# Gathers of a graph layer read decoded records directly, in turns written out, each gather after the landing of the one two places ahead

## What was changed

`gather_stage` and its copies go. GpSimd and VectorE read each tile's record in `records`, at a constant place, and the loops over turns on GpSimd, VectorE, TensorE, ScalarE and SyncE are written out in full. The waits for a copy become waits for the part of `records` that holds the set (`part_of`). The four semaphores that counted a set's four landings become sixteen, one for each tile of the ring. TensorE waits for each tile before its multiplication and not for the whole set before the first one. New in front of each gather, but for the first two, is a wait until the gather two places ahead has landed (`landed`). The wait for TensorE to be done with set k - 4 stays.

```diff
@@ -39,15 +39,6 @@
 
     def reach(self, mark):
         self.eng.wait_ge(self.sem, mark)
-
-    def enter(self, turn, per_turn):
-
-        self.before, self.per_turn = self.count, per_turn
-        self.base, self.count = turn * per_turn + self.before, 0
-
-    def leave(self, turns):
-        assert self.count == self.per_turn, (self.count, self.per_turn)
-        self.base, self.count = 0, self.before + turns * self.per_turn
 
 
...
@@ -380,8 +370,7 @@
         s_qn = sem("s_qn")
         s_mix = sem("s_mix")
         s_mix_added = sem("s_mix_added")
-        s_list = [sem(f"s_list{i}") for i in range(2)]
-        s_message = [sem(f"s_message{i}") for i in range(SETS)]
+        s_message = [[sem(f"s_message{i}_{j}") for j in range(SET)] for i in range(SETS)]
...
@@ -428,6 +417,9 @@
         block = whole.enter_context(nc.Block())
         LISTED = [64 * len(range(i, K, 4)) for i in range(4)]
         PARTS = [(0, 1), (1, 5), (5, 9), (9, RSEG)]
+
+        def part_of(k):
+            return 1 + sum(b * P <= k * SET for a, b in PARTS)
         x_full = x[0:(NB - 1) * P, :].rearrange("(b p) c -> p b c", p=P)
         x_pairs = x[0:(NB - 2) * P, :].rearrange("(g u p) c -> g p u c", u=2, p=P)
...
@@ -516,11 +508,6 @@
                 sp.wait_ge(s_h_out[slot], STORED[slot])
             sp.dma_start(bias_in[:, 0, :], gnn_b.partition_broadcast(P)).then_inc(s_first_w, 16)
             sp.dma_start(bias_in[:, 1, :], mix_bproj.partition_broadcast(P)).then_inc(s_first_w, 16)
-            def stage_list(turn, half):
-                first_tile = turn * SETS * SET if isinstance(turn, int) else sp.snap(turn * (SETS * SET))
-                sp.dma_start(gather_stage[:, half * SETS:(half + 1) * SETS, :, :].rearrange("p s j w -> p (s j) w"),
-                             records[:, ds(first_tile, SETS * SET), :]).then_inc(s_list[half], 16)
-
             for seg in range(RSEG):
                 if seg == 2:
...
@@ -529,10 +516,6 @@
                 if seg >= 2:
                     sp.wait_ge(s_join_psum, seg - 1)
                 bring_list(seg)
-                if seg == 3:
-                    sp.wait_ge(s_records, 1)
-                    for half in range(2):
-                        stage_list(half, half)
             sp.wait_ge(s_records, len(PARTS))
 
...
@@ -540,9 +523,6 @@
                              xt_dram[ds(pair, 1), :, :].rearrange("a p n -> p (a n)")).then_inc(s_xt_in[half], 16)
             bring_xt(PAIRS - 1, 0)
             bring_xt(0, 1)
-            for half in range(2):
-                sp.wait_ge(s_agg, half * SETS + SETS)
-                stage_list(half + 2, half)
 
             def bring_x(i, half):
 
...
@@ -551,41 +531,33 @@
                     sp.wait_ge(s_mix, pair - 1)
                     load_last_pair(sp, x_in[:, half, :, :], s_x_in[half])
                 else:
-                    if not isinstance(pair, int):
+                    if pair >= 2:
                         sp.wait_ge(s_mix, pair - 1)
                     sp.dma_start(x_in[:, half, :, :], x_pairs[ds(pair, 1), :, :, :].rearrange("a p u c -> p (a u) c")).then_inc(s_x_in[half], 16)
 
-            def stage_turn(i, half, free=None, need=None, pair=None):
-
-                if pair is not None:
-                    sp.wait_ge(free, need)
-                    bring_xt(pair, half)
-                sp.wait_ge(s_agg, i * RING + (half * SETS + SETS - RING))
-                stage_list(i * 2 + half, half)
+            def stage_turn(half, free, need, pair):
+
+                sp.wait_ge(free, need)
+                bring_xt(pair, half)
 
             def stage_context(i, half):
-                stage_turn(i, half, s_v_psum, i * 2 + (half - 3), i * 2 + (half - 3))
+                stage_turn(half, s_v_psum, i * 2 + (half - 3), i * 2 + (half - 3))
 
             def stage_mix(i, half):
-                stage_turn(i, half, s_q_psum, i * 2 + (half - MIX_TURN - 2), i * 2 + (half - MIX_TURN - 1))
+                stage_turn(half, s_q_psum, i * 2 + (half - MIX_TURN - 2), i * 2 + (half - MIX_TURN - 1))
                 bring_x(i, half)
-            with sp.Fori(2, MIX_TURN // 2) as i:
+            for i in range(2, MIX_TURN // 2):
                 for half in range(2):
                     stage_context(i, half)
             stage_context(MIX_TURN // 2, 0)
-            stage_turn(MIX_TURN // 2, 1)
             B1 = MIX_TURN // 2 + 1
             for half in range(2):
-                stage_turn(B1, half, s_v_psum, PAIRS, half)
+                stage_turn(half, s_v_psum, PAIRS, half)
                 bring_x(B1, half)
-            with sp.Fori(B1 + 1, MIX_LAST) as i:
+            for i in range(B1 + 1, MIX_LAST):
                 for half in range(2):
                     stage_mix(i, half)
             stage_mix(MIX_LAST, 0)
-            for t in range(MIX_TURN + 1 + PAIRS, TURNS_G):
-                stage_turn(t // 2, t % 2)
-            sp.wait_ge(s_agg, TURNS_G * SETS + SETS - RING)
-            stage_list(TURNS_G, TURNS_G % 2)
 
 
             sp.wait_ge(s_added, TSETS)
@@ -743,27 +715,24 @@
             steps.settle()
             pool.engine_nop().then_inc(s_late, 1)
 
-            def gather_set(slot):
+            def landed(tile):
+
+                k, j = tile // SET, tile % SET
+                pool.wait_ge(s_message[k % SETS][j], k // SETS * 16 + 16)
+
+            def gather_set(k):
                 pass_gate()
                 for j in range(SET):
+                    if k or j >= 2:
+                        landed(k * SET + j - 2)
                     pool.indirect_dma_start(
-                        out=message[:, slot % SETS, j, :], out_offset=None, in_=h_table,
-                        in_offset=Offset(ap=gather_stage[:, slot, j, 0:1], axis=0)).then_inc(s_message[slot % SETS], 16)
-            for slot in range(RING):
-                pool.wait_ge(s_list[slot // SETS], 16)
-                if slot >= SETS:
-                    pool.wait_ge(s_agg, slot - SETS + 1)
-                gather_set(slot)
-            with pool.Fori(1, TSETS // RING) as i:
-                for slot in range(RING):
-                    pool.wait_ge(s_list[slot // SETS], i * 16 + 16)
-                    pool.wait_ge(s_agg, i * RING + (slot - SETS + 1))
-                    gather_set(slot)
-            for slot in range(TSETS % RING):
-                k = TSETS // RING * RING + slot
-                pool.wait_ge(s_list[slot // SETS], TSETS // RING * 16 + 16)
-                pool.wait_ge(s_agg, k - SETS + 1)
-                gather_set(slot)
+                        out=message[:, k % SETS, j, :], out_offset=None, in_=h_table,
+                        in_offset=Offset(ap=records[:, k * SET + j, 0:1], axis=0)).then_inc(s_message[k % SETS][j], 16)
+            for k in range(TSETS):
+                pool.wait_ge(s_records, part_of(k))
+                if k >= SETS:
+                    pool.wait_ge(s_agg, k - SETS + 1)
+                gather_set(k)
 
...
@@ -1009,7 +978,7 @@
                     act.activation(v_sb[:, :, :, 0:P], made, ACT.Copy).then_inc(s_v, 1)
             act.wait_ge(s_late, 2)
             split_k(0, first=True)
-            with act.Fori(1, PAIRS) as unit:
+            for unit in range(1, PAIRS):
                 split_k(unit)
...
@@ -1240,13 +1209,10 @@
 
             def aggregate(k, slot, first=False):
                 pe.wait_ge(s_select, k + 1)
-                if first:
-                    pe.wait_ge(s_message[slot % SETS], slot // SETS * 64 + 64)
-                else:
-                    pe.wait_ge(s_message[slot % SETS], (k - slot % SETS) * 16 + 64)
                 if not (first and slot < 2):
                     pe.wait_ge(s_added, k - 1)
                 for j in range(SET):
+                    pe.wait_ge(s_message[k % SETS][j], k // SETS * 16 + 16)
                     ps = bank[(slot % 2) * 2 + j // 2][:, (j % 2) * C:(j % 2 + 1) * C]
                     last = nc.tensor.matmul(ps, select[:, slot % 2, j, :], message[:, slot % SETS, j, :], start=True, stop=True)
...
@@ -1331,7 +1297,7 @@
                         context(first)
             context_turn(1, 0, first=True)
             context_turn(1, 1)
-            with pe.Fori(2, MIX_TURN // 2) as i:
+            for i in range(2, MIX_TURN // 2):
                 for half in range(2):
                     context_turn(i, half)
...
@@ -1807,9 +1773,9 @@
 
             dve.wait_ge(s_late, 2)
             V.tensor_scalar(past_tile[:, :], iota_tile[:, :], tiles_f[:, 2:3], None, ALU.is_ge).then_inc(s_past, 1)
-            def select_tile(slot, j):
-                return V.tensor_scalar(select[:, slot % 2, j, :], iota_n[:, :], gather_stage[:, slot, j, 1:2].bitcast(F32),
-                                       gather_stage[:, slot, j, 2:3].bitcast(F32), ALU.is_equal, ALU.mult)
+            def select_tile(k, j):
+                return V.tensor_scalar(select[:, k % 2, j, :], iota_n[:, :], records[:, k * SET + j, 1:2].bitcast(F32),
```

(20 more changed lines are left out.)

## The program it belongs to

```python
def _L0_gnn_ref(H, edge_index, edge_vals, W, b):
    HW = H @ W
    row, col = (edge_index[0], edge_index[1])
    msgs = edge_vals[:, None] * HW[col]
    AHW = jax.ops.segment_sum(msgs, row, num_segments=N_NODES)
    return AHW + b

def _L0_mix_ref(x, Wq, Wkv, Wproj, bproj):
    ...
    D_inv = 1.0 / jnp.maximum(jnp.einsum('bhnd,bhd->bhn', q, k_sum), 1e-06)
    context = jnp.einsum('bhnd,bhne->bhde', k, v)
    attn = jnp.einsum('bhnd,bhde->bhne', q, context) * D_inv[..., None]
    ...
    return out

def _L0_ffn_ref(x, Wg, bg, bias, W1, b1, W2, b2):
    ...
    h = jax.nn.relu(jnp.einsum('td,edh->teh', x_flat, W1) + b1)
    y = jnp.einsum('teh,ehd->ted', h, W2) + b2
    out = jnp.einsum('ted,te->td', y, combine)
    return out.reshape(x.shape)

edge_index = jnp.stack([src, dst])
xn = _layernorm(x, axis=-1)
x = x + _L0_gnn_ref(xn, edge_index, edge_weight, L0_gnn_W, L0_gnn_b) + _L0_mix_ref(xn[None], ...)[0]
x = x + _L0_ffn_ref(_layernorm(x, axis=-1)[None], ...)[0]
```

## The kernel as it stood

| what | value |
|---|---|
| median of 3 runs | 3912.51 us (3911.41 to 3916.41) |
| the profiled execution's own time | 3915.14 us |
| its span in the profile | 3913.3 us |
| TensorE matmul, busy | 2921.5 us (75%) |
| VectorE, busy | 2596.5 us (66%) |
| GpSimd, busy | 2541.2 us (65%) |
| ScalarE, busy | 640.5 us (16%) |
| all DMA, mean over the span | 134 GB/s |
| granted TensorE clock, mean | 0.895 |

### One profiled run, no edit

How to read it: one execution, slowest core, us unless ns; L and a number is a source line. 1 busy time by engine, 2 the same in 40 slices (tenths; PEclk the granted TensorE clock), 3 DMA queues, 4 the chain that set the end, 5 groups by cost and what they waited for, 6 DMA issues and landing times. The chain is left out here.

```text
span 3913.3 us, 56654 instructions
## 1 busy us (share of the span) xinstructions
PE 2921.5 (75%) x16406; PEld 2403.1 (61%) x16407; DVE 2596.5 (66%) x6331; ACT 640.5 (16%) x1335; POOL 2541.2 (65%) x2431
## 2 busy tenths in 40 slices
PE   5957767466676767676777777777765699999998
PEld 5846666255555555555555555555532588888887
DVE  8899888165555555556888888888876444454444
ACT  8222222310000000000000000000023122122221
POOL 0048888567777777777777777777726477744444
PEclk9997777688989898988888998899887899999999
DMA  5857764544333433334444444444373355544443
GB/s 178 271 171 226 210 212 160 183 119 118 119 119 118 119 117 118 119 119 124 131 128 127 131 130 129 127 130 131 117 236 118 82 115 121 119 77 72 72 73 56
DMA packets 363113, 522.67 MB, mean 134 GB/s; under 512 B 69240, under 2 KB 282748, under 8 KB 363004
## 3 DMA queue, kind: packets, MB, share of 16 engines
q0 software_dynamic: 130944, 275.64, 27.6%
q1 hardware_dynamic: 181523, 190.28, 16.0%
q10 hardware_dynamic: 50537, 55.32, 4.5%
HBM read 378.21 MB, written 140.28 MB: 132 GB/s over the span
## 5 line engine op out<-in xcount | busy, mean ns | idle before, releaser
L749 POOL DMA_INDIRECT message<-h_table,gather_stage x1660 | 1600.3, 964 | 544.1 <-issue 468.0
L1251 PE MATMUL bank<-message,select 128*128 128x256 f32 x3320 | 895.0, 418 | 347.2 <-issue 282.9
L1818 DVE TENSOR_TENSOR acc<-acc,bank 128x256 f32 x1660 | 698.6, 421 | 545.2 <-PE bank L1251 380.9
L1251 PEld LDWEIGHTS bank<-message,select 128*128 128x128 f32 x3320 | 659.1, 206 | 534.8 <-issue 349.9
L710 POOL DMA_INDIRECT lists<-placed,dest_i x300 | 382.1, 1274 | 324.7 <-ACT placed L936 238.1
L803 POOL DMA_INDIRECT out<-acc,row_of x224 | 351.1, 1567 | 356.7 <-DVE acc L2233 233.5
L1811 DVE TENSOR_SCALAR select<-iota_n,gather_stage 128x128 f32<-128x128 f32 x1660 | 467.5, 360 | 15.6 <-ACT acc L977 12.0
L1499 PE MATMUL bank<-w,acc 128*128 x1792 | 409.1, 382 | 6.4 <-DVE acc L2217 6.4
L1486 PE MATMUL bank<-fx_t,acc 128*128 128x256 f32 x1792 | 407.0, 380 | 1.6 <-ACT fx_t L1072 1.6
L1486 PEld LDWEIGHTS bank<-fx_t,acc 128*128 128x128 f32 x1792 | 341.7, 191 | 48.8 <-issue 2.1
L1499 PEld LDWEIGHTS bank<-w,acc 128*128 128x128 f32 x1792 | 334.2, 191 | 49.1 <-issue 7.3
(11 more groups left out here) (305 smaller groups left out, 3666.9 us busy)
## 6 DMA issues: line engine op xcount, KB each, us to landing
rows<-block_dram SPq DMA_DIRECT2D x75, 514.5 KB
acc<-x_sorted SPq DMA_DIRECT2D x112, 260.0 KB, 2.9
message<-h_table,gather_stage POOLq DMA_INDIRECT x1660
xt_in<-xt_dram SPq DMA_DIRECT2D x98, 256.0 KB, 2.8
x_sorted<-blank_rows ACTq DMA_DIRECT2D x42, 390.0 KB
lists<-zeros_list SPq DMA_DIRECT2D x8, 1664.0 KB, 15.2
read_back<-lists SPq DMA_DIRECT2D x13, 1024.0 KB, 6.1
x_sorted<-blank_rows SPq DMA_DIRECT2D x2, 6370.0 KB
```

The source lines that it names most:

```text
L749: pool.indirect_dma_start(out=message[:, slot % SETS, j, :], out_offset=None, in_=h_table, in_offset=Offset(ap=gather_stage[:, slot, j, 0: ...
L1251: last = nc.tensor.matmul(ps, select[:, slot % 2, j, :], message[:, slot % SETS, j, :], start=True, stop=True)
L1818: added = V.tensor_tensor(to, to, ps, ALU.add)
```

## Forecast, written ahead of the run

GpSimd issuing gathers was taken as the bound, 1.25 us each; the limit of two in flight adds about 0.20 us a gather over 1660, 330 us, with perhaps 5 us saved at the start: 4240 us, range 4075 to 4410 us.

## Measured

Change in run time: +12.8%.

| what | before | after |
|---|---|---|
| median | 3914.5 us (3909.03 to 3917.91) | 4413.11 us (4409.94 to 4417.04) |
| span of the profiled execution | 3913.3 us | 4413.3 us |
| first to last start of a gather | 742.6 to 2869.4 us | 743.1 to 3370.9 us |
| mean granted TensorE clock | 0.895 | 0.837 |

The kernel became slower: the ratio is 1.1276, with a 95% interval of 1.1264 to 1.1288, or 499 us. The forecast was 4240 us, 4075 to 4410 us.

A forecast was written before the change was run, and what follows sets the result against it.

The forecast's parts named there:

- GpSimd's issue bounds the phase: Gather phase, 742.6 to 2869.4 us: 1660 gathers fill 2127 us at a period of 1.25 us; TensorE follows.
- A limit of two in flight, and a landing of some 2.8 us: GpSimd's gathers: each starts some 2.8 us plus issue after the one two places ahead, against 2.50 us before.
- The restart behind the wait: GpSimd, issue between a landing and the next gather's start: between 0 and 0.3 us, an estimate.
- Typical landings were summed, not the mean: All 1660 gathers: landings read at two gathers, 2.71 and 2.89 us, gave 0.15 to 0.30 us added each.
- 0.20 us a gather: Time the wait adds to each of 1660 gathers, taken from 0.15 to 0.30 us: 330 us in all.
- The removed copies win about 5 us: Start of the gather phase: only the first gather was released by a staged copy, worth perhaps 5 us.
- The written-out turns: Engines' loops over turns: writing them out saves address work, on engines that wait for GpSimd anyway; no size given.
- The strongest other side: Landings reach GpSimd within 2.5 us, no wait felt, only staging goes: about 3905 us; faster by over 0.2% had 0.06.

## Looking back

### Why the prediction was wrong in its size and right in its mechanism

**The main cause.** Each gather now waits until the one two places ahead has landed, and a landing takes longer than two gathers take to issue. GpSimd was the engine that set the pace of this phase, so the waits lengthen the kernel. With that wait alone taken out of the changed kernel it took 3913.37 us, 0.9997 of before (0.9987 to 1.0006), instead of 4413.11 us; with the wait put into the kernel before, whose copies and other engines' loops stayed, it took 4399.89 us (one execution). The idle time of GpSimd before gathers rose from 544.1 to 1051.0 us while its busy time on them stayed (1600.3 and 1592.7 us).

**GpSimd's issue bounds the phase: right.** The prediction read that from a steady period of 1.25 us, of which 0.95 us is the gather and 0.30 us the gap behind it. Every microsecond added between the gathers was found again in the span: first to last start grew by 501 us, the span by 500 us.

**A limit of two in flight, and a landing of some 2.8 us: right.** It was read from the last gather of all, behind which nothing else queues, and from TensorE's first use of its rows. The changed kernel lists 2.7 us as the median from start to landing. With a single gather in flight the parts stood alone: 2.72 us to TensorE's use in the quiet stretch shown, 2.79 us in the median of the phase. By the fit of the Trainium skill, page "DMA: Bandwidth & Descriptors", section "Anatomy of one DMA — SWDGE (gpsimd) path", a DMA takes about 2.0 us plus its bytes at 436 GB/s; for 128 KB that is an estimate of 2.3 us. The measured 2.7 us, counted from the start of GpSimd's 0.95 us of issue, decides.

**The restart behind the wait: mis-sized.** The restart is the time from the landing to the start of the next gather. The prediction gave it 0 to 0.3 us, and its 1.45 us a gather left about 0.1 us for it behind a landing of 2.8 us. It measured 0.22 us between TensorE's start on the landed rows and GpSimd's next gather. Gathers that wait for nothing stand 0.30 us apart, and a gap of nearly that size is paid behind the landing; that it is the same work is a guess that no run tests. The typical two periods came to 3.01 us, 1.505 us for one, where 1.45 us had been summed: 1659 x (1.505 - 1.45) = 91 us. The same section of the Trainium skill says that a wait is served on the issuing sequencer before dispatch; the trace agrees, as the wait stands as idle time of GpSimd in front of the gather and the restart comes after it.

**Typical landings were summed, not the mean: the term left out.** The prediction multiplied a typical landing by 1660. The mean period was 1.584 us, so 1659 x (1.584 - 1.505) = 131 us lie above the typical one, most of them in late landings, of up to 6.1 us. Without the wait landings were as late, up to 6.9 us, but were absorbed by the sets in flight; in the kernel before only 1659 x (1.282 - 1.255) = 45 us lay above the steady period. The sum by what was measured: 1659 x (1.505 - 1.255) = 415 us for the steady wait, plus 131, minus 45, is 501 us. So this term is 86 us, and with the 91 us of the restart it makes up the 173 us by which 4413 us passed the forecast of 4240 us, within a few us. The prediction's 0.20 us a gather should have been 0.30 us, and the time passed the top of the range, 4410 us, by 3 us. Of the 131 us, 52 us came from the attention's loads beside the gathers: with these cut to 64 bytes the changed kernel took 4360.8 us, while without the wait the same cut changed nothing (3913.53 us against 3913.37 us). Some 20 us lay in the first 40 gathers, as before the change (23 us). Some 19 us are a pause at every 98th gather, which starts about 1.4 us later than its landing explains (with one gather in flight 4.38 us behind the one ahead of it, in place of 3.00 us); it appears only in kernels with the wait. The cause of this pause, and of the last 40 us of late landings, was not found.

**The removed copies win about 5 us: wrong, they win nothing.** Without the wait the changed kernel is the same as the one before. In the changed kernel the first gather started at 743.1 us instead of 742.6 us, released by VectorE's decoding of the records in place of the copy. The written-out turns and the waits by tile cost and win nothing either by that run.

**The strongest other side, that landings reach GpSimd within 2.5 us: fell.** The shortest landing in the changed kernel was 2.6 us. With the wait moved to the gather three places ahead a typical landing does come before its turn, and the time was 3938.22 us, 1.0055 of before (1.0038 to 1.0072).

### What to carry to other kernels

A wait for the transfer n places ahead sets the period to (landing + restart) / n wherever that exceeds the issue period: work it out with the landing from start to use, the restart (0.22 us here behind TensorE's first use of the rows) and the mean of the landings rather than their median, and compare it with the period of issue. Here three in flight cost 0.6% and two 12.8%, so the step from harmless to costly is one place. A tight limit also removes the slack that hid late landings, so transfers that ran free beside the stream (52 us of loads here) begin to cost time.

### What the runs showed of the hardware that was not expected

TensorE's granted clock fell as the gathers became sparser, and TensorE's busy time rose for the same work. Windows over the gather phase of four kernels, in this order: the one before; the changed one without the wait; the changed one; and the one with a single gather in flight, here 3000 us of the phase (stretch, its length, busy us of PE, PEld, DVE, ACT and POOL, granted clock, DMA share, GB/s):

```profile
740.00:2870.00 2130.00, 1497.02 (x5820) 1174.78 (x5817) 1461.85 (x3650) 174.70 (x289) 1599.99 (x1660) 0.89 0.42 126
```

```profile
740.00:2870.00 2130.00, 1590.11 (x5824) 1125.97 (x5826) 1463.77 (x3651) 174.59 (x289) 1601.48 (x1660) 0.89 0.42 126
```

```profile
740.00:3371.00 2631.00, 1907.02 (x5829) 1235.91 (x5830) 1473.18 (x3659) 174.62 (x289) 1591.86 (x1660) 0.79 0.34 102
```

```profile
2000.00:5000.00 3000.00, 1547.57 (x3430) 906.18 (x3428) 897.82 (x2180) 80.68 (x146) 931.97 (x986) 0.60 0.18 52
```

The matmul share is 1497.02 / 2130 = 0.70 before and 1907.02 / 2631 = 0.72 after, which looks as if TensorE had as much to do as before. But the changed kernel also multiplies tile by tile. Without the wait and otherwise the same it has a share of 1590.11 / 2130 = 0.75 at a clock of 0.89; the wait takes that to 0.72 at 0.79, and with one gather in flight it is 1547.57 / 3000 = 0.52 at 0.60. The clocks are means over stretches at 2.4 GHz and at 1.2 GHz. In the same order a matmul of the aggregation took 418, 423, 497 and 628 ns in the mean. So the share fell by less than the period grew, because the slower clock lengthened the matmuls. No loss of time shows: in the changed kernel no gather waited for TensorE, the experts' stage behind the last gather took as long as before, and with one gather in flight the period was still landing plus restart.
